# Residual loads of both halves together, three signed copies moved to ScalarE, and five convolution taps moved behind two low parts

**Trace summary.** One profiled execution on the slowest core, in us unless ns is written; L12 is line 12 of the kernel. 1 busy time (PEld: TensorE's weight loads), 2 busy tenths in 40 slices (PEclk: granted clock), 3 DMA queues, 4 the chain that ended last, 5 costly groups with the idle time before them and its releaser, 6 DMA issues. The chain is left out here.

```text
span 3580.5 us, 45779 instructions
## 1 busy us (share of the span) xinstructions
PE 3167.7 (88%) x17184; PEld 2331.5 (65%) x17184; DVE 2802.9 (78%) x3721; ACT 1919.2 (54%) x3091; POOL 1.3 (0%) x8
## 2 busy tenths in 40 slices
PE   5598998989989899898989989899898998989979
PEld 4457576675766758577575766758667586675838
DVE  6789777787878878777797877977778787788844
ACT  4555645556464563645546465564655646456352
POOL 0000000000000000000000000000000000000000
PEclk9799999999999999999999999999999999999999
DMA  4356666566665665656566565656656656565566
GB/s 143 99 164 220 188 194 200 166 208 195 197 195 174 208 201 183 212 166 211 171 208 198 182 206 169 212 186 192 201 174 203 201 186 205 175 202 193 183 188 200
DMA packets 539354, 676.37 MB, mean 189 GB/s; under 512 B 46944, under 2 KB 440320, under 8 KB 539136
## 3 DMA queue, kind: packets, MB, share of 16 engines
q1 hardware_dynamic: 539136, 673.46, 59.6%
HBM read 404.90 MB, written 268.44 MB: 188 GB/s over the span
## 5 line engine op out<-in xcount | busy, mean ns | idle before, releaser
L968 DVE SCALAR_TENSOR_TENSOR xr<-padded,dw_sb,xr 128x1024 f32<-128x1024 f32 x1024 | 1272.0, 1279 | 1.5
L831 ACT ACTIVATE turned<-pslot 128x504 f32<-128x504 f32 (+1 forms) x256 | 148.0, 578 | 653.0 <-PE pslot L525 653.0
L955 DVE TENSOR_TENSOR fxl<-xs,fxh 128x1024 fp32r<-128x1024 f32 x256 | 306.3, 1221 | 212.4 <-ACT fxh L744 212.3
L744 ACT ACTIVATE fxh<-xs 128x1024 fp32r<-128x1024 f32 x256 | 267.9, 1058 | 355.8 <-PE pslot L525 354.4
L525 PE MATMUL pslot<-fxh,wrh 128*128 128x512 f32 x1024 | 419.5, 410 | 40.7 <-DVE fxl L955 40.4
L525 PE MATMUL pslot<-eh,wah 128*128 128x256 f32 (+1 forms) x1152 | 344.0, 299 | 107.1 <-DVE xs L1194 66.0
L525 PE MATMUL pslot<-fxh,pwh 128*128 128x512 f32 x1024 | 426.0, 416 | 0.0
L1194 DVE SCALAR_TENSOR_TENSOR xs<-pslot,po_b,xs 128x512 f32<-128x512 f32 x512 | 359.9, 745 | 70.3 <-PE pslot L525 70.3
L525 PE MATMUL pslot<-fxl,pwh 128*128 128x512 f32 x1024 | 414.7, 405 | 0.0
L525 PE MATMUL pslot<-fxh,pwl 128*128 128x512 f32 x1024 | 413.7, 404 | 0.0
L525 PE MATMUL pslot<-fxl,wrh 128*128 128x512 f32 x1024 | 404.9, 395 | 0.0
(11 more groups left out here) (104 smaller groups left out, 5018.1 us busy)
## 6 DMA issues: line engine op xcount, KB each, us to landing
xs<-in_x SPq DMA_DIRECT2D x128, 1024.0 KB, 6.1
xs<-in_x SPq DMA_DIRECT2D x480, 256.0 KB, 4.1
out_y<-xs SPq DMA_DIRECT2D x480, 256.0 KB, 2.8
rows_to_columns<-staged SPq DMA_DIRECT2D x256, 256.0 KB, 3.8
cols<-rows_to_columns SPq DMA_DIRECT2D x128, 512.0 KB, 3.8
columns_to_rows<-staged SPq DMA_DIRECT2D x128, 512.0 KB, 3.0
pix<-columns_to_rows SPq DMA_DIRECT2D x128, 512.0 KB, 4.9
xs<-in_x SPq DMA_DIRECT2D x32, 192.0 KB, 4.9
```

The source lines that it names most:

```text
L744: nc.scalar.activation(fxh[:, tiles, :], xs[:, k % 2, tiles, :], ACT.Copy).then_inc(x_high, 1)
L831: nc.scalar.activation(dst[:, :, 0:n, 1:S], src[:, :, 3:(3 - n if n < 4 else None):-1, S - 1:0:-1], ACT.Copy)
L955: nc.vector.tensor_tensor(fxl[:, tiles, :], xs[:, k % 2, tiles, :], fxh[:, tiles, :].bitcast(F32), ALU.subtract).then_inc(x_low, 1)
L968: nc.vector.scalar_tensor_tensor(out=conv_out(t, j), in0=conv_view(t, j, tap), scalar=dw_sb[:, t, tap:tap + 1], in1=conv_out(t, j), op0=AL ...
```

**Old kernel.**

| what | us |
| --- | --- |
| median of three (lowest to highest) | 3584.88 (3583.17 to 3585.1) |
| the profiled execution, its own time | 3582.66 |
| its span | 3580.5 |
| TensorE (PE) busy | 3167.7, 88% |
| VectorE (DVE) busy | 2802.9, 78% |
| ScalarE (ACT) busy | 1919.2, 54% |
| granted TensorE clock, mean | 0.956 of full speed |
| from 400 to 3400 us: PE L525 idle for DVE fxl L1180 | 38.4, 14 times |
| the same stretch: PE L674 idle for DVE half_sq L1101 | 61.5, 13 times |
| the same stretch: PE L525 idle for DVE xs L1194 | 60.9, 90 times |

**Computes.**

```python
xr = relu(bn(depthwise_conv3x3(einsum('bchw,oc->bohw', x, reduce_w) + reduce_b)))   # 512 -> 256 channels
f = fft2(xr, norm='ortho')
qn = f / norm(f, axis=pixels)                                   # 8 heads of 32 channels
attn = softmax((qn @ qn.T * temperature).real)
out = ifft2(attn @ f.real, norm='ortho').real
g = sigmoid(relu(mean(xr) @ gate_w1.T + gate_b1) @ gate_w2.T + gate_b2)
fwm = ifft2(f * fft2(g * xr)).real
y = einsum('bchw,oc->bohw', concat([out, fwm]), post_w) + post_b + x
```

**Patch.** In `load_res`' loop both halves of piece k + 2 are loaded after the second half of piece k is stored; before, the second half's load came one store later, behind the first store of piece k + 1. ScalarE writes the signed copies of D1 units 0, 1 and 2 itself, right behind its staging copy, and VectorE leaves them out. Of the taps, one of A 6 and the four of A 7 now stand behind D4 1. The number of taps is the same.

```diff
--- before.py
+++ after.py
@@ -24,9 +24,10 @@
 CONV_ROWS = 16
 NCONV = S // CONV_ROWS
 CONV_OPS = len(TAPS) * 2
-CONV_EARLY = {("D2", 0): 4, ("D2", 1): 4, ("D2", 2): 2, ("D2", 3): 3, ("D2", 4): 3, ("D2", 5): 2, ("D2", 6): 2, ("D2", 7): 2, ("A", 6): 5, ("A", 7): 4}
+CONV_EARLY = {("D2", 0): 4, ("D2", 1): 4, ("D2", 2): 2, ("D2", 3): 3, ("D2", 4): 3, ("D2", 5): 2, ("D2", 6): 2, ("D2", 7): 2, ("A", 6): 4}
 POST_TAPS = {"E1": 1, "D4": 1, "P0": 1, "P1": 1}
 ROW_TAPS = 4
+MIRROR_ACT = 3
 LEAD_TAPS = {3: 3, 4: 3, 5: 3, 6: 3, 7: 3}
 MIDDLE = NCONV - 1
 LOWEST = sum(t // 3 < 2 for t in TAPS) * 2
@@ -115,7 +116,9 @@
 def post_taps(u):
 
     kind, i = u
-    return 0 if i == 0 and kind in ("E0", "E1") or kind == "D4" and i < 2 else POST_TAPS.get(kind, 0)
+    if u == ("D4", 1):
+        return 5
+    return 0 if i == 0 and kind in ("E0", "E1", "D4") else POST_TAPS.get(kind, 0)
 
 
 def conv_before(p):
@@ -485,11 +488,10 @@
                         for dst, src in halves(out, b, k, half, xs[:, k % 2]):
                             sp.dma_start(dst, src).then_inc(stored[half][k % 2], 16)
 
-                        n = 2 * k + half - 1
-                        if n >= 0 and n // 2 + 2 < NCH:
-                            kb, hb = n // 2, n % 2
-                            sp.wait_ge(stored[hb][kb % 2], stored_count(kb, b))
-                            load_res(b, kb + 2, hb)
+                        if half and k + 2 < NCH:
+                            for h in range(2):
+                                sp.wait_ge(stored[h][k % 2], stored_count(k, b))
+                                load_res(b, k + 2, h)
                 for k in range(2):
 
                     for half in range(2):
@@ -854,6 +856,10 @@
                         spec = pslot[:, k, :].rearrange("p (a m c) -> p m a c", a=2, m=2)
                         nc.scalar.activation(staged[:, n % NST].rearrange("p (m a c) -> p m a c", m=2, a=2), spec,
                                              ACT.Copy).then_inc(rows_staged, 1)
+                        if i < MIRROR_ACT:
+                            mirror = half_sq[:, i % 2, :].rearrange("p (m c) -> p m c", m=3)
+                            nc.scalar.activation(mirror[:, 0:2, :], spec[:, 1, :, :], ACT.Copy,
+                                                 scale=sign[:, 0:1]).then_inc(emptied[k], 1)
                         if i == 1:
                             relu(MIDDLE, CONV_OPS * NCONV * b)
                         if i in (2, 3):
@@ -1094,10 +1100,13 @@
                             step(nc.vector.tensor_reduce(tot[:], sums[:], AX_X, ALU.add), "tot")
                             step(nc.vector.tensor_reduce(tsq[:], ssq[:], AX_X, ALU.add), "tsq")
                     elif kind == "D1":
-                        dve.wait_ge(rows_staged, i + 1 + NG * b)
+                        if i >= MIRROR_ACT:
+                            dve.wait_ge(rows_staged, i + 1 + NG * b)
                         spec = pslot[:, k, :].rearrange("p (a m c) -> p m a c", a=2, m=2)
                         mirror = half_sq[:, i % 2, :].rearrange("p (m c) -> p m c", m=3)
-                        if row_group(i) < NG - 1:
+                        if i < MIRROR_ACT:
+                            pass
+                        elif row_group(i) < NG - 1:
                             nc.vector.tensor_scalar(mirror[:, 0:2, :], spec[:, 1, :, :], sign[:, 0:1], None,
                                                     ALU.mult).then_inc(emptied[k], 1)
                         else:
```

**After the run.** New time over old: 0.9842, so faster.

The changed kernel takes 3528.45 us (median of four, 3526.41 to 3530.03) against 3584.53 us, a ratio of 0.9842 (95% interval 0.9829 to 0.9854). That is 56.1 us, or 3.7 us for each of the 15 images that have a next one.

What follows compares the result with a forecast made beforehand. The prediction took TensorE to be held, where the change acts, by slots VectorE frees late. Its terms summed to about 3.9 us an image, 58 us over 15 images, less a little given back: 3530 us, range 3500 to 3560.

Steps and rivals of the forecast that it cites:

- its three terms: Gains per image: taps at D4 2.7 to 3.4 us, signed copies at D1 0.7 us, earlier residual loads 0.3 us.
- the place of the five taps: At D4, with four taps in front, VectorE frees the slot just when TensorE asks: 2.7 to 3.4 us an image.
- the moved taps would fall mostly into VectorE's idle time: Behind D4, five taps of 6.0 us in all fall mostly into VectorE's idle time, 3.40 us before the first output piece.
- given back behind it: At the last stage, which VectorE enters late, a little of the 58 us gain is lost; no separate size given.
- The signed copies on ScalarE: At D1, TensorE's 4.74 us wait for a signed copy behind taps was little on the path; net gain 0.7 us an image.
- Net 0.7 us an image: Row stage: ScalarE's chain starts where its 1.32 us idle began, with one added 0.6 us copy behind that point.
- The residual loads: Last stage: 47.9 us of VectorE's load waits go, but it mostly waits for f's high part anyway; 0.3 us an image.

**Why the prediction was right, and where it was right by luck.**

The time, 3528.45 us, lies 1.6 us beside the forecast of 3530. That close a hit is luck: of its three terms one was too small, and one had the wrong sign.

**The main cause of the gain is the place of the five taps.** Moved alone they took the kernel from 3584.32 to 3521.69 us, 4.2 us an image. The prediction had counted 2.7 to 3.4 us. It had named the stop, that VectorE works through nine taps while ScalarE's high part lies ready, and TensorE stops 2.75 us for the low part. It left out what the stop does behind itself: in the kernel before, TensorE's granted clock was 0.84 over the 20.8 us from D4 0 to E0 1, that is, it ran at its lower level, 1.2 GHz, for about 6.7 us of them (2 x 0.16 x 20.8), and with the taps moved it was 1.00, the full 2.4 GHz, and the stage took 15.9 us. When TensorE was given useless matmuls in the stop, with the taps left where they were, the first low part came as late as ever and the kernel took 3537.18 us, 47.5 us less. So the clock was worth 3.1 us an image, about three quarters of the gain. From that filled kernel to the one with the taps moved alone lie 15.5 us, so the stop itself, which was all that the prediction had counted here, gave only 1.0 us an image once the clock was kept. The trace agrees with the Trainium skill, page "TensorE: Matmul & The Clock Gate", section "What's actually happening": the throttled state is the default, and activity releases it.

**That the moved taps would fall mostly into VectorE's idle time was nearly right.** In the trace of the changed kernel they end at 1975.4 us, and TensorE, which before had kept VectorE waiting for the first output, now stops 0.88 us for VectorE. This is why the stage from D4 0 to E0 1 lost 4.9 us and not the sum of the stop, 2.75, and the clock, 3.1. A little more was given back behind it, as forecast: the rest of the image took 70.1 us instead of 69.4.

**The signed copies on ScalarE were a loss, where the prediction had counted a gain of 0.7 us an image.** This is the step that failed: "Net 0.7 us an image". It had reckoned that ScalarE's 1.32 us of idle would go and one added copy of 0.6 us would come into its chain. The idle did go: in an image without low clock the row stage, from the start of an image to the first matmul of A 0, took 39.1 us with only the copies moved, against 40.2 before. But the copies also moved TensorE's stops. Before, it stood for 4.74 us while the relu, which the next rows had to wait for anyway, was still being made. Much of the time at the low level passed in that stop, and of the slow matmuls behind it ScalarE waited only for the first eight. Afterwards it stood in several shorter pieces, up to 2.73 us, behind the relu, and the slow matmuls fell on the path: in a traced image of the changed kernel a D1 took 1.98 us and not 1.09, ScalarE stood 1.54 us for it, and the stage took 42.6 us at a clock of 0.88. The clock's mean over the whole stage hardly tells this, since the low level only moved: from 24 us of the image to the end of the stage it was 1.00 before, 0.90 with the copies alone and 0.85 with the whole change. Alone the copies cost 11.0 us (3595.32), taking them out of the changed kernel gave 7.8 us (3520.69), and added to the moved taps, with the loads of before, they cost 13.8 us (3535.48 against 3521.69). With the stops filled by repeated transposes and matmuls the changed kernel took 3496.5 us, 32 us less; the stage took 39.6 us on average instead of 41.8, and from 24 us on it ran at 1.00 in all 13 of these images. So the clock behind the stops is shown as the cause of the loss. The Trainium skill, the same page, section "A second HAM failure mode: psum-queue depth-cycling", tells of the same kind of loss: short, frequent idle times of TensorE between groups of matmuls make the clock swing between its two levels. Here the stops behind the relu were of 1.22, 1.29 and 2.73 us. By that rule the filled kernel should gain, and it did.

**The residual loads were sized about right.** The prediction gave them 0.3 us an image, since it took VectorE to be held next by the high part anyway. With the loads of before put back the kernel took 3535.48 us, 7.0 us or 0.5 us an image more; without the moved copies the same change made 1.0 us. Of the 48.5 us of VectorE's waits for the loads, 38.5 came back as waits for ScalarE, as expected, but only 10.3 of them for the high part; 28.2 were for the turned half of the output.

In sum, per image, the gains and losses can be added in two orders. The taps gave 4.2 us where 2.7 to 3.4 were counted. Then the loads gave 0.1 and the copies took 0.5; or, with the copies first, they took 0.9 and the loads gave 0.5, where 0.7 and 0.3 us of gain were counted. Both orders come to the 3.7 measured. The total was close by luck, because the clock, which no term held, paid in one place and cost in another.

**What to carry to other kernels.**

A stop of TensorE costs its length and the slow matmuls behind it, and the second can be larger, as it was here (3.1 us against 1.0): read the granted clock stage by stage, with the mean time of the same matmul in each. Before a wait is taken from one place, look where TensorE's idle time goes, since in this kernel a long stop beside a relu that was needed anyway was cheaper than shorter ones behind it. And an engine whose next operand is ready soon should not start a run of optional work that ends after it: nine taps in front of the low parts were what made the stop.

**What the runs showed of the hardware.**

Useless work made the kernel faster, twice: 2.9 us more of matmuls an image took 47.5 us off the kernel before, and about 3.5 us more took 32 us off the changed kernel. The level of the clock in the row stage was not the same in every image of one run: with the copies moved alone, it was 0.88 in one image and 1.00 in another, and the stage took 42.6 and 39.1 us for the same instructions.
